# Latent attention: the order of scores, turns, queries and rotated-row copies

## The edit

TensorE's list for a pair was scores of both heads, query 0, turn 0, query 1, turn 1, values, output. It becomes scores 0, turn 0, scores 1, turn 1, query 0, query 1, values, output. ScalarE's list was rotated rows 0, turn 0, rotated rows 1, turn 1, exponentials of both heads, values. It becomes turn 0, turn 1, exponentials 0, rotated rows 0 and 1, exponentials 1, values. VectorE's, GpSimd's and SyncE's lists stay as they are.

```diff
--- before.py
+++ after.py
@@ -1792,19 +1792,18 @@
             parts(pe, a_ps[h][:], z.wa_hi[:, 2 * i + h], z.wa_lo[:, 2 * i + h], qc_hi[:, columns(it)],
                   qc_lo[:, columns(it)], start=True, stop=True).then_inc(q_proj, 1)
 
-        def pe_scores(pe, it, i):
+        def pe_scores(pe, it, i, h):
             S = it * PAIRS + i
-            for h in range(2):
-                pe.wait_ge(q_sum, 2 * S + h + 1)
-                if not known_before(it, i, 1):
-                    pe.wait_ge(masked, 2 * S - 1 + h)
-                for b in range(GROUP):
-                    c = slice(b * P, (b + 1) * P)
-                    keys = (it * GROUP + b) * P
-                    at = slice(keys, keys + P) if isinstance(it, int) else ds(keys, P)
-                    mm = pe.matmul(sc_ps[h][:, c], q[:, i % 2, h, c], z.key[:, h, at], start=(b == 0), stop=(b == GROUP - 1),
-                                   skip_group_check=True)
-                mm.then_inc(scores_done, 1)
+            pe.wait_ge(q_sum, 2 * S + h + 1)
+            if not known_before(it, i, 1):
+                pe.wait_ge(masked, 2 * S - 1 + h)
+            for b in range(GROUP):
+                c = slice(b * P, (b + 1) * P)
+                keys = (it * GROUP + b) * P
+                at = slice(keys, keys + P) if isinstance(it, int) else ds(keys, P)
+                mm = pe.matmul(sc_ps[h][:, c], q[:, i % 2, h, c], z.key[:, h, at], start=(b == 0), stop=(b == GROUP - 1),
+                               skip_group_check=True)
+            mm.then_inc(scores_done, 1)
 
         def pe_turn(pe, it, i, h):
             S = it * PAIRS + i
@@ -1848,15 +1847,13 @@
             for i in range(PAIRS):
                 before, before2 = shifted(it, i, -1, first, last), shifted(it, i, -2, first, last)
                 ahead = shifted(it, i, AHEAD, first, last)
-                pe_scores(pe, it, i)
+                for h in range(2):
+                    pe_scores(pe, it, i, h)
+                    if before:
+                        pe_turn(pe, *before, h)
                 if ahead:
                     pe_query(pe, *ahead, 0)
-                if before:
-                    pe_turn(pe, *before, 0)
-                if ahead:
                     pe_query(pe, *ahead, 1)
-                if before:
-                    pe_turn(pe, *before, 1)
                 if before:
                     pe_values(pe, *before)
                 if before2:
@@ -1903,15 +1900,13 @@
         def act_pass(act, it, first=False, last=False):
             for i in range(PAIRS):
                 before, ahead = shifted(it, i, -1, first, last), shifted(it, i, AHEAD, first, last)
+                if before:
+                    act_turn(act, *before, 0)
+                    act_turn(act, *before, 1)
+                act_exp(act, it, i, 0)
                 if ahead:
                     act_straight(act, *ahead, 0)
-                if before:
-                    act_turn(act, *before, 0)
-                if ahead:
                     act_straight(act, *ahead, 1)
-                if before:
-                    act_turn(act, *before, 1)
-                act_exp(act, it, i, 0)
                 act_exp(act, it, i, 1)
                 if before:
                     act_values(act, *before)
```

## What the kernel has to compute

```python
# x: (16, 128, 256), kv = ctx_2048: (16, 128, 256), 16 heads of 128, R = 64
kv_c = kv @ W_kvc                 # 64 latent columns
q_c = q @ W_dq                    # 96 latent columns, q = layernorm(x)
q_nope = (q_c @ W_uq).reshape(b, lq, H, HD).transpose(0, 2, 1, 3)
q_rope = _rope((q_c @ W_qr).reshape(b, lq, H, R).transpose(0, 2, 1, 3), lq)
k_nope = (kv_c @ W_uk).reshape(b, lk, H, HD)
v = (kv_c @ W_uv).reshape(b, lk, H, HD)
k_rope = _rope(kv_c @ W_kr, lk)
# _rope: [x1*cos - x2*sin, x1*sin + x2*cos] on the two halves of the last axis
scores = (einsum(q_nope, k_nope) + einsum(q_rope, k_rope)) * scale
scores = where((k_ids <= seg_id) & (k_ids >= seg_id - 8), scores, -1e30)
out = einsum(softmax(scores), v).reshape(b, lq, H * HD) @ W_o
x = x + out
```

## The kernel as it stood

| what | value |
|---|---|
| time, median of 3 runs | 1540.55 us (1534.66 to 1542.45) |
| the profiled execution: time, span | 1538.19 us, 1536.3 us |
| TensorE matmuls busy, whole span | 1437.6 us, 94% |
| granted TensorE clock, whole span | 0.975 |
| scores of the latent attention, first to last matmul start | 1079.0 to 1321.9 us |
| 1140 to 1260 us: busy TensorE / VectorE / ScalarE / GpSimd | 116.1 / 84.8 / 90.7 / 77.6 us |

### Profiler output for the unedited kernel

One profiled execution on the slowest core, in us unless ns is written; L12 is line 12 of the kernel. 1 busy time (PEld: TensorE's weight loads), 2 busy tenths in 40 slices (PEclk: granted clock), 3 DMA queues, 4 the chain that ended last, 5 costly groups with the idle time before them and its releaser, 6 DMA issues. The chain is left out here.

```text
span 1536.3 us, 25776 instructions
## 1 busy us (share of the span) xinstructions
PE 1437.6 (94%) x9260; PEld 1271.9 (83%) x9260; DVE 853.4 (56%) x1674; ACT 714.1 (46%) x1984; POOL 647.8 (42%) x522
## 2 busy tenths in 40 slices
PE   4799999999999987999999999998899999779997
PEld 4689999989999976888888888884788888768886
DVE  5733434334345775533333443458677767778885
ACT  4565544445454444322222222235677777634442
POOL 0043421331234540465463737330566666325553
PEclk9899999999999989999999999999899999989998
DMA  6201010010000002323231323510111111000000
GB/s 226 107 1 48 36 56 1 1 32 25 1 1 1 1 1 75 86 66 114 62 113 62 113 61 114 174 41 4 39 36 35 35 34 36 8 0 15 11 14 18
DMA packets 37016, 73.19 MB, mean 48 GB/s; under 512 B 6996, under 2 KB 13460, under 8 KB 35384
## 3 DMA queue, kind: packets, MB, share of 16 engines
q1 hardware_dynamic: 35256, 69.16, 14.6%
q10 hardware_dynamic: 1664, 2.76, 0.6%
HBM read 61.27 MB, written 2.24 MB: 41 GB/s over the span
## 5 line engine op out<-in xcount | busy, mean ns | idle before, releaser
L1255 POOL TENSOR_TENSOR in_lo<-inner,in_hi 128x512 fp32r<-128x512 f32 x100 | 129.4, 1294 | 238.6 <-ACT in_hi L1194 238.6
L1189 ACT ACTIVATE m_bank<-m_bank 128x512 f32<-128x512 f32 x100 | 58.1, 582 | 293.9 <-PE m_bank L950 293.9
L1228 DVE TENSOR_TENSOR gated<-m_bank,spread_cw 128x512 f32<-128x512 f32 x100 | 69.1, 691 | 214.2 <-ACT m_bank L1189 210.6
L721 POOL TENSOR_TENSOR b_prob<-b_prob,b_rec 128x512 f32<-128x512 f32 x64 | 66.7, 1042 | 255.3 <-DVE b_rec L684 255.3
L948 PE MATMUL m_bank<-m_hT_hi,m_hi 128*128 128x512 f32 x400 | 159.5, 399 | 0.6 <-DVE gated L1228 0.6
L949 PE MATMUL m_bank<-m_hT_lo,m_hi 128*128 128x512 f32 x400 | 158.7, 397 | 0.0
L950 PE MATMUL m_bank<-m_hT_hi,m_lo 128*128 128x512 f32 x400 | 158.6, 397 | 0.0
L619 ACT ACTIVATE b_prob<-b_prob,b_nmax 128x128 f32<-128x128 f32 x256 | 99.2, 389 | 79.4 <-DVE b_nmax L678 79.4
L950 PE MATMUL m_bank<-m_hi,in_lo 128*128 128x256 f32 x400 | 112.8, 282 | 0.0
L949 PE MATMUL m_bank<-m_lo,in_hi 128*128 128x256 f32 x400 | 112.3, 281 | 0.0
L948 PE MATMUL b_ring<-hT_hi,w_hi 128*128 128x512 f32 x256 | 107.4, 419 | 4.9 <-DVE ao_lo L651 2.6
(11 more groups left out here) (310 smaller groups left out, 4320.2 us busy)
## 6 DMA issues: line engine op xcount, KB each, us to landing
spread_cw<-cw_rows SPq DMA_DIRECT2D x104, 128.0 KB, 3.0
w_raw<-in_w_attn SPq DMA_DIRECT2D x8, 1024.0 KB, 5.9
t_swapped<-t_straight SPq DMA_DIRECT2D x128, 64.0 KB, 2.0
m_raw<-in_w_moe SPq DMA_DIRECT2D x20, 384.0 KB, 3.8
spread_cw<-cw_rows SPq DMA_DIRECT2D x16, 224.0 KB, 3.0
fw_raw<-in_w_ffn SPq DMA_DIRECT2D x1, 3072.0 KB, 9.9
spread_cw<-cw_rows SPq DMA_DIRECT2D x16, 192.0 KB, 2.9
spread_cw<-cw_rows SPq DMA_DIRECT2D x16, 160.0 KB, 2.7
```

What stands on the lines that cost most here:

```text
L721: pool.tensor_tensor(prob[:, h], prob[:, h], over_groups(rec[:, j % 2, h]), ALU.mult).then_inc(norm_done, 1)
L1189: act.activation(g_ps[i % 2][:], g_ps[i % 2][:], ACT.Silu).then_inc(silu_done, 1)
L1228: ve.tensor_tensor(gated[:, par], g_ps[par][:], spread_cw[:, j], ALU.mult).then_inc(gated_done, 1)
L1255: pool.tensor_tensor(in_lo[:, i % RING], inner[:, i % 2], in_hi[:, i % RING].bitcast(F32), ALU.subtract).then_inc(in_lod, 1)
```

## On the chip

The edit cost 2.8% of the run time.

The changed kernel took 1579.87 us, median of 4 runs (1578.08 to 1581.03), beside 1539.34 us for the kernel before, median of 4 (1534.66 to 1542.45): ratio 1.0285, 95% interval 1.026 to 1.031, 40.5 us slower. The profiled execution took 1579.6 us, its span is 1577.7 us, its granted clock 0.972 against 0.975.

What follows compares the result with a forecast made beforehand. The prediction took TensorE to bound the latent attention before, and afterwards an 8.86 us loop through the swap transfers; about 29 pairs growing 1.1 us give 32 us, less the last pairs' return, for 1571 us, range 1555 to 1585.

Steps and rivals of the forecast that it cites:

- TensorE's wait ahead of the second turn goes, 0.26 us a pair: Latent attention: TensorE no longer idles until ScalarE has copied the first turn, 0.26 us a pair, with no work added.
- A ring through the transfers closes, 8.86 us a pair: Latent attention: product through maximum 2.61, exponentials 1.56, copy 0.59, transfers 3.9, start and release 0.1 each: 8.86 us against 7.69.
- VectorE should wait nearly 2 us a pair for the transfers, TensorE for GpSimd or for q: Latent attention: VectorE waits nearly 2 us a pair for swap transfers, TensorE for GpSimd's normalised rows or q.
- 29 pairs of 1.1 us, 32 us in all, less what the last pairs give back, for 1571 us: About 29 of 32 pairs grow some 1.1 us each, 32 us, less the last pairs, which fetch nothing ahead: 1571 us.
- The range of 1555 to 1585 us, for landings of 1.9 to 3.0 us: Forecast time range, covering a loop of 8.3 to 9.3 us as the swap transfers' landings spread from 1.9 to 3.0 us.

## Review

### Why the prediction was right, and where its sum fell short

The change made the kernel 2.85% slower (1539.34 to 1579.87 us) because ScalarE's copies of the rotated rows, which feed the swap transfers, were put behind the even head's exponentials. Before, the transfers were started 5.2 us ahead of the sine product that needs them and took 3.9. Now four exponentials stand between VectorE's maximum and that copy, and VectorE makes that maximum only after the sine product of the previous pair. Sine product, low part of the values, mask and maximum (2.61 us), release (0.03), exponentials (1.68), first copy (0.62) and transfers (3.83) form a ring of 8.77 us. A steady pair takes 8.77 us where a pair took 7.76 on average.

- *TensorE's wait ahead of the second turn goes, 0.26 us a pair.* The wait went. With TensorE's new order and the copies ahead of all exponentials, twelve pairs in the middle took 7.58 us each instead of 7.80, so the size was about right. But the first three pairs took 2.1 us more, and the kernel took 1533.19 us against 1534.34 for the kernel before, ratio 0.9986 (0.9968 to 1.0003), no difference clear of the noise.
- *A ring through the transfers closes, 8.86 us a pair.* Right: 8.77. Its terms missed by little and in both directions: the exponentials took 1.68 us where 1.56 was put, and the releases 0.03 where 0.2 was put. With ScalarE's new list alone, TensorE's as before, the kernel took 1577.34 us, ratio 1.0276, the whole loss. With the copies ahead of all exponentials the loss was gone. With 0.60 us of VectorE's work moved from the ring into its wait the pair fell by 0.59 us, and the kernel from 1579.87 to 1558.97 us. With one transfer for a head's rotated rows instead of two (the swap left out) the transfers took 2.86 us instead of 3.83, and the pair fell to 8.35 us, as the sine product grew from 0.69 to 1.21 us.
- *VectorE should wait nearly 2 us a pair for the transfers, TensorE for GpSimd or for q.* VectorE waits 1.5 us. TensorE waits for GpSimd's normalised rows, 1.2 us in a steady pair. This wait is a result and no cause: with ScalarE's new list alone it was 0.2 us and the pair was still 8.77. Nor is TensorE's clock the cause: from 1140 to 1260 us it was granted at 0.97 in the changed kernel and at 0.99 with ScalarE's new list alone, for the same 8.77.
- *29 pairs of 1.1 us, 32 us in all, less what the last pairs give back, for 1571 us.* This is the step that was mis-sized. The sum came out at 32 us and 40.5 were measured. The growth of a steady pair was near enough: 28 x (8.77 - 7.76) = 28.3 us. Missing was VectorE's work that not every pair has: the copy of a group's values, the addition to X, and the early statistics of the last group. It stands between sine product and mask, in the ring. Before, those pairs were no longer than the rest (7.7 to 7.9 us), as VectorE had over 2 us of idle time in a pair. In the ring nine pairs grew from 8.77 to between 9.74 and 10.19 us, 10.7 us together. 28.3 + 10.7 = 39.0, and the first few pairs and rounding make up the rest of 40.3. The last pairs gave nothing back: from the last sine product to the last of the scores it took 7.9 us before (1314.0 to 1321.9) and 8.0 after (1353.4 to 1361.4).
- *The range of 1555 to 1585 us, for landings of 1.9 to 3.0 us.* The measured 1579.87 us lies in it, but for another reason, and that is luck: the landings from 1140 to 1260 us stayed between 1.9 and 2.4 us and the steady pair at 8.77, and the distance from 1571 us came mostly from the nine long pairs.

### What to carry to other kernels

A producer's place in an in-order list is judged by the slack of its slowest consumer chain, here a copy that starts transfers of 3.9 us, and not by the engine that looks busiest. Before moving such a copy behind other work, ask whether that work waits for something which the transfer's own consumer stands in front of: if so, a ring closes, and where its length is above the time of an iteration so far, it is the new one, here 8.77 us. Then count what else stands in the ring, the work of single iterations too, as work that was free in an engine's idle time is paid there, here 10.7 us over nine pairs. The Trainium skill has the short form (DMA: Bandwidth & Descriptors, section "Rules for kernel authors": issue the DMA early, compute, wait late); this case shows the price of issuing it late, 1.0 us in each of 28 pairs.

### What the runs showed of the hardware

Some instructions of VectorE that read SBUF were held until the running instruction of GpSimd had ended. With one transfer for a head's rotated rows instead of two, the sine product (both inputs in SBUF) started at 1184.44, while a 1.04 us instruction of GpSimd ran from 1184.06; it took 1.21 us instead of 0.69 and ended at 1185.65, 0.55 us after GpSimd's end. Not all were held: in the changed kernel VectorE's maximum, which reads SBUF alone, took its usual 0.69 us at 1189.29, while GpSimd's additions ran from 1188.31 to 1191.01. The group's copy of 128x768 was held in the two main kernels. The whole timeline of the changed kernel:

```profile
1159.32 2.82 POOL L2012 TENSOR_TENSOR t_q<-t_q,t_rot 64x512 f32<-64x512 f32 x2 [1.34 <-DVE t_rot L1919]
1159.52 1.50 DVE L1959 COPY t_val<-l_val 128x768 f32 x1
...
1304.95 1.27 POOL L2012 TENSOR_TENSOR t_q<-t_q,t_rot 64x512 f32<-64x512 f32 x1 [1.09 <-DVE t_rot L1919]
...
1305.39 1.26 DVE L1959 COPY t_val<-l_val 128x768 f32<-128x768 f32 x1
```

of the kernel before:

```profile
1150.45 1.52 POOL L2026 TENSOR_TENSOR t_prob<-t_prob,t_rec 128x512 f32<-128x512 f32 x1 [0.50 <-DVE t_rec L1942]
...
1151.59 0.80 DVE L1964 COPY t_val<-l_val 128x768 f32 x1
```

and, with the low part of the values ahead of the sine product, where GpSimd's additions start only at 1154.90:

```profile
1154.50 0.55 DVE L1959 COPY t_val<-l_val 128x768 f32 x1
```

With GpSimd idle at its start the copy took 0.55 us. Before, it began 0.38 us ahead of GpSimd's end (1151.97) and ended 0.42 us after it (1152.39). In the changed kernel it fell behind the start of GpSimd's addition, took 1.50 us in two groups and 1.26 in a third, and there ended 0.43 us after GpSimd's end (1306.22, 1306.65). So the two long pairs of 10.19 us owe more than half of their excess of 1.42 us to the meeting of two engines: with the copy at 0.55 us the same pair had an excess of 0.47 (8.65 us, 1153.89 to 1162.54, against 8.18).

The other order shows too: GpSimd's normalised rows that started at 1150.45, while the sine product of 1150.38 ran, took 1.52 us, where those of 1184.06 in the kernel with one transfer a head, which started ahead of the sine product, took 1.04.

The Trainium skill has a mechanism for this (SBUF — State Buffer, section "Who interferes with whom"): VectorE and GpSimd share a port pair under an exclusive lock; a VectorE instruction with two SBUF inputs contends with a GpSimd instruction that reads SBUF, and so does a copy in a 2-port mode, where the engine that issues first holds the pair for the whole instruction. The traces agree, with 1.21 and 1.50 us instead of 0.69 and 0.55; that the copy ran in a 2-port mode no run here shows.
